# Haar-wavelet attention block: wide butterflies, a ring of three, other orders at both ends

## The diff under test

Seven things change together. (1) In slots with a tile to fuse, except `LAST` ones, ScalarE applies all four relus, two of them in place in PSUM, and VectorE makes two butterflies and two cells that are twice as wide as instructions; TensorE's order of subbands changes. (2) The ring `xre` has three buffers until the tail and the fourth buffer holds a second gate chunk. (3) Odd tiles below 21 are fused in the projection's banks. (4) In `LAST` the butterflies come ahead of `channel_max`. (5) The preparation is reordered and partly moved to ScalarE. (6) The tail's four gating slots add `x` by DMA. (7) In some slots `upper`/`lower` of the next tile come earlier.

```diff
+        gates = [sigb[:, :], xre[:, RING - 1, 0:CPX]]
-        pp = [ctx.enter_context(nc.psum_tensor(f"pp{j}", [P, 512], F32)) for j in range(4)]
+        pps = ctx.enter_context(nc.psum_tensor("pps", [P, 2048], F32))
+        pp = [pps[:, j * 512:(j + 1) * 512] for j in range(4)]
...
+        def other(k):
+            return 3 <= k < LAG and k % 2 == 1
+        def bank(k, o):
+            return (pp if other(k) else pf)[o]
         def adding(kc, i):
-            return kc + LAG < NT
+            return kc + LAG < NT or kc + LAG - NT in GATED
+        THREE = 2 * (NT - LAG)
+        home = [g % 3 for g in range(THREE)]
+        tail_homes = [3] + home[-3:]
+        home += [tail_homes[g % 4] for g in range(2 * LAG)]
+        def wide(g):
+            k = g // 2 + LAG
+            return k < NT and k % TILES != LAST
...
             def load_sig(s, c):
-                need(sp, mult_done, CT * (NCH * s.nb + c))
-                sp.dma_start(sigb[:, :], sig_dram[...]).then_inc(sigb_landed, 16)
+                need(sp, mult_done, CT * (NCH * s.nb + max(c - 1, 0)))
+                sp.dma_start(gates[c % 2], sig_dram[...]).then_inc(sigb_landed[c % 2], 16)
...
             # project
-                for n, j in enumerate((LH, LL, HH, HL)):
+                for j in (HL, HH, LL, LH) if wide(g) else (LH, LL, HH, HL):
+                    if g > 0 and wide(g - 1):
+                        if j in (HL, HH):
+                            pe.wait_ge(r_ready, relus_upto(g - 1) + (1 if j == HL else 2))
+                        else:
+                            pe.wait_ge(sd_ready, butterflies_upto(g))
...
             # relus
+                for n, j in enumerate((HL, HH, LL, LH) if wide(g) else ()):
+                    act.wait_ge(p_psum, 4 * g + 1 + n)
+                    if j in (HL, HH):
+                        need(act, sd_ready, butterflies_upto(g))
+                    nc.scalar.activation(relu[:, n, 0:n_px] if j in (HL, HH) else pp[j][:, 0:n_px],
+                                         pp[j][:, 0:n_px], ACT.Relu, bias=...).then_inc(r_ready, 1)
...
             # butterflies
+                if wide(g):
+                    dve.wait_ge(r_ready, relus_upto(g + 1))
+                    need(dve, cell_ready, 2 * g)
+                    low = pps[:, 0:1024].rearrange("p (l n) -> p l n", l=2)[:, :, 0:n_px]
+                    for c, op in enumerate((ALU.add, ALU.subtract)):
+                        to = sd[:, c, :].rearrange("p (l n) -> p l n", l=2)[:, :, 0:n_px]
+                        nc.vector.tensor_tensor(to, low, relu[:, :, 0:n_px], op).then_inc(sd_ready, 1)
+                    return
...
             # cells
+                if wide(g):
+                    rows = to.rearrange("p (y r w c) -> p r c y w", r=2, w=W2, c=2)
+                    s0, s1 = (sd[:, :, at:at + n_px].rearrange("p c (y w) -> p c y w", w=W2) for at in (0, PXM))
+                    for row, op in enumerate((ALU.add, ALU.subtract)):
+                        nc.vector.tensor_tensor(rows[:, row, :, :, :], s0, s1, op).then_inc(cell_ready, 1)
+                    return
...
             # ScalarE, preparation and slots
+            x_upper(0, 0)
+            for o in range(CT):
+                act.wait_ge(scale_ready, 1)
+                act.wait_ge(fh_ready, 4 * (o + 1))
+                nc.scalar.activation(fh[:, o, :, :], fh[:, o, :, :], ACT.Copy, scale=t1[:, 2, o:o + 1]
+                                     ).then_inc(fhs_ready, 1)
...
+                if s.load_next and other(s.k) != other(s.k + 1):
+                    x_upper(s.k + 1, 1)
                 if s.a:
...                     # relus of the fusion's banks
-                if s.load_next:
+                if s.load_next and other(s.k) == other(s.k + 1):
                     x_upper(s.k + 1, 1)
...
             # VectorE, preparation and slots
+            dve.wait_ge(w_landed, 16)
+            haar(0)                      # sums and differences of unscaled weights
...                                      # the batch norm's factors, as before
+            scale_and_bias(v1, slice(0, CT))
+            haar(1)
+            x_lower(0, 0)
...
+                early = s.c and wide(2 * s.kc)
+                if s.c_next and not s.next_is_first and early:
+                    lower(s.kn)
...
                     gate(s, GATED[s.phase][0])
+                if ahead:
+                    butterflies(s, 0)
+                    cells(s, 0)
+                    if s.c_next:
+                        lower(s.kn)
                 if s.a:
                     channel_max(s)
```

More of the change, by code:

```diff
@@ L226, in haar_block @@
         sig_stored = sem("sig_stored")
-        sigb_landed = sem("sigb_landed")
+        sigb_landed = [sem(f"sigb_landed{p}") for p in range(2)]
         last_landed = [sem(f"last_landed{h}") for h in range(2)]
@@ L253, in haar_block, with before @@
         LAST = LAG - TILES
+        def other(k):
+            return 3 <= k < LAG and k % 2 == 1
+        def before(k):
+            return max((j for j in range(max(k - 3, 0), k) if other(j) == other(k)), default=-1)
+        def bank(k, o):
+            return (pp if other(k) else pf)[o]
         def need(eng, s, value):
@@ L281, in span_of, with turns @@
             return block, block * GROUP, (FIRST[t] + ROWS[t]) * W2 - block * GROUP
+        THREE = 2 * (NT - LAG)
+        home = [g % 3 for g in range(THREE)]
+        tail_homes = [3] + home[-3:]
+        home += [tail_homes[g % 4] for g in range(2 * LAG)]
+        def turns(g):
+            return sum(home[n] == home[g] for n in range(g))
         def uses(g, by_dma):
-            return sum(adding(*divmod(n, 2)) == by_dma for n in range(g % RING, g + 1, RING))
+            return sum(home[n] == home[g] and adding(*divmod(n, 2)) == by_dma for n in range(g + 1))
         def pooled(kc):
@@ L298, in wait_lower, with relus_upto, butterflies_upto @@
                 eng.wait_ge(lo_pool, kc + LAG - NT)
+        def wide(g):
+            k = g // 2 + LAG
+            return k < NT and k % TILES != LAST
+        def relus_upto(g):
+            return sum(4 if wide(n) else 2 for n in range(g))
+        def butterflies_upto(g):
+            return sum(2 if wide(n) else 4 for n in range(g))
         block = ctx.enter_context(nc.Block())
@@ L360, in body @@
                     load_residual(s.kn, 0)
-                if s.phase in GATED and s.a:
-                    load_sig(s, GATED[s.phase][1])
+                if s.phase in GATED and s.a and GATED[s.phase][1] + 1 < NCH:
+                    load_sig(s, GATED[s.phase][1] + 1)
                 if s.load_second:
@@ L396, in _ @@
             for p in range(RING):
-                sp.wait_ge(stored[p], 16 * len(range(p, 2 * NT, RING)))
+                sp.wait_ge(stored[p], 16 * home.count(p))
         @block.gpsimd
@@ L443, in sum_x @@
                     part_of = slice(n * px_of(kc), (n + 1) * px_of(kc))
-                    x = xre[:, g % RING, part_of]
+                    x = xre[:, home[g], part_of]
                     ins = nc.gpsimd.tensor_tensor(x, x, cell[:, g % 2, part_of], ALU.add)
@@ L457, in body @@
                     channel_sum(s)
+                if s.c_next and not s.next_is_first and pooled(s.kn) and not s.a:
+                    lower(s.kn)
                 if s.c and adding(s.kc, 0):
@@ L473, in _ @@
             pe.transpose(pm[:, 0:5 * (CT + NB)], vrows, ident[0:5 * (CT + NB), 0:5 * (CT + NB)]).then_inc(v_psum, 1)
[L474 to L477, removed]
+            for o in range(CT):
+                pe.wait_ge(fhs_ready, o + 1)
+                for q in range(4):
+                    for i in range(CT):
                         mm = pe.transpose(pp[q][:, (i * CT + o) * P:(i * CT + o + 1) * P],
                                           fh[:, o, q, i * P:(i + 1) * P], ident[:, :])
-                mm.then_inc(wf_psum, 1)
+                    if o == CT - 1:
+                        mm.then_inc(wf_psum, 1)
             def prepare_late():
@@ L523, in fusion @@
             def fusion(s, i):
+                if s.k == 3 and i == 0:
+                    pe.wait_ge(wplo_ready, 4)
                 n_px = px_of(s.k)
@@ L530, in fusion @@
                         excite_channels(s)
+                    if s.k == 0 and i == 0:
+                        pe.wait_ge(wflo_ready, q + 1)
                     for o in range(CT):
-                        if i == 0 and q == 0:
-                            need(pe, f_ready, CT * (s.k - 1) + o + 1)
+                        if i == 0 and q == 0 and before(s.k) >= 0:
+                            pe.wait_ge(f_ready, CT * before(s.k) + o + 1)
                         for m, (w, v) in enumerate(((wf_hi, xh), (wf_lo, xh), (wf_hi, xl))):
-                            mm = pe.matmul(pf[o][:, 0:n_px].rearrange("p (y w) -> p y w", w=W2),
+                            mm = pe.matmul(bank(s.k, o)[:, 0:n_px].rearrange("p (y w) -> p y w", w=W2),
```

(74 more changed lines are left out.)

96 lines of the change are left out of this document (44 added, 52 removed).

## What the kernel has to compute

```python
ll, lh, hl, hh = haar_dwt(x)                       # sums/differences of each 2x2 block, times 0.5
fused = relu(bn1(conv1x1(cat(ll, lh, hl, hh), fusion_w, fusion_b)))      # 1024 -> 256 channels
sp_in = cat(mean over channels, max over channels)
spatial_out = sigmoid(conv7x7(sp_in, sa_w)) * fused
ch_map = sigmoid(mlp(mean over pixels) + mlp(max over pixels))           # of spatial_out
projected = relu(bn2(conv1x1(ch_map * spatial_out, proj_w, proj_b)))     # 256 -> 1024 channels
ll, lh, hl, hh = split(projected)
out = haar_idwt(ll, lh, hl, hh) + x
# haar_idwt: a=(ll+lh+hl+hh)/2, b=(ll+lh-hl-hh)/2, c=(ll-lh+hl-hh)/2, d=(ll-lh-hl+hh)/2
```

## Where the time went without the edit

| | |
|---|---|
| time, median of 3 (lowest to highest) | 2432.77 us (2432.01 to 2437.65) |
| the profiled execution | 2437.94 us, span 2436.1 us |
| TensorE busy, matmuls | 2318.6 us, 95% |
| VectorE busy | 2146.2 us, 88% |
| ScalarE busy | 1088.8 us, 45% |
| GpSimd busy | 524.1 us, 22% |
| DMA | 271 GB/s on average |
| accumulating DMA of x, issue to landing | 9.6 us |
| store of 960 KB, issue to landing | 5.7 us |

### Profiler output for the unedited kernel

How to read it: one execution, slowest core, us unless ns; L and a number is a source line. 1 busy time by engine, 2 the same in 40 slices (tenths; PEclk the granted TensorE clock), 3 DMA queues, 4 the chain that set the end, 5 groups by cost and what they waited for, 6 DMA issues and landing times. The chain is left out here.

```text
span 2436.1 us, 30288 instructions
## 1 busy us (share of the span) xinstructions
PE 2318.6 (95%) x11109; PEld 2046.7 (84%) x11109; DVE 2146.2 (88%) x2774; ACT 1088.8 (45%) x1441; POOL 524.1 (22%) x491
## 2 busy tenths in 40 slices
PE   6999999999999999999999999999999999997897
PEld 5787789888898888988898888989789888885786
DVE  6877889898889988899888998889989898889898
ACT  3445544454444544455343544445444453434432
POOL 0111111111111111111111111111111111147899
PEclk9999999999999999999999999999999999998999
DMA  4455699999999999999999999999999999997798
GB/s 161 159 180 194 189 281 297 279 301 267 284 280 289 284 276 268 293 286 294 271 281 275 300 269 277 294 277 282 287 269 294 281 293 276 275 278 264 277 346 318
DMA packets 112616, 660.54 MB, mean 271 GB/s; under 512 B 17682, under 2 KB 18772, under 8 KB 112212
## 3 DMA queue, kind: packets, MB, share of 16 engines
q1 hardware_dynamic: 86260, 488.21, 52.4%
q0 software_dynamic: 26208, 170.41, 37.8%
HBM read 448.24 MB, written 210.33 MB: 270 GB/s over the span
## 5 line engine op out<-in xcount | busy, mean ns | idle before, releaser
L511 PE MATMUL pp<-y_hi,wp_hi 128*128 128x480 f32 (+1 forms) x1792 | 679.0, 379 | 62.3 <-DVE sd L821 49.6
L535 PE MATMUL pfs<-x_hi,wf_hi 128*128 128x480 f32 (+1 forms) x1792 | 668.7, 373 | 17.8 <-DVE x_lo L775 14.7
L511 PE MATMUL pp<-y_lo,wp_hi 128*128 128x480 f32 (+1 forms) x1792 | 673.0, 376 | 0.0
L511 PE MATMUL pp<-y_hi,wp_lo 128*128 128x480 f32 (+1 forms) x1792 | 671.2, 375 | 0.0
L535 PE MATMUL pfs<-x_lo,wf_hi 128*128 128x480 f32 (+1 forms) x1792 | 665.0, 371 | 0.0
L535 PE MATMUL pfs<-x_hi,wf_lo 128*128 128x480 f32 (+1 forms) x1792 | 664.8, 371 | 0.0
L598 ACT ACTIVATE x_hi<-xin 128x1920 fp32r<-128x1920 f32 (+1 forms) x224 | 419.5, 1873 | 476.2 <-PE pfs L535 471.7
L775 DVE TENSOR_TENSOR x_lo<-xin,x_hi 128x1920 fp32r<-128x1920 f32 (+1 forms) x224 | 461.6, 2061 | 169.3 <-ACT x_hi L598 169.3
L626 ACT ACTIVATE relu<-pp,t 128x480 f32<-128x480 f32 (+1 forms) x448 | 287.2, 641 | 396.7 <-PE pp L511 373.0
L427 POOL DMA_DIRECT2D xre<-in_x_dram x182 | 159.9, 879 | 1380.7 <-DVE xre L838 1380.7
L511 PEld LDWEIGHTS pp<-y_hi,wp_hi 128*128 128x128 f32 x1792 | 342.8, 191 | 117.3 <-DVE sd L821 60.4
(11 more groups left out here) (94 smaller groups left out, 1236.3 us busy)
## 6 DMA issues: line engine op xcount, KB each, us to landing
xin<-in_x_dram SPq DMA_DIRECT2D x160, 960.0 KB, 7.4
out_dram<-xre SPq DMA_DIRECT2D x160, 960.0 KB, 5.7
xre<-in_x_dram POOLq DMA_DIRECT2D x130, 960.0 KB, 9.6
xin<-in_x_dram SPq DMA_DIRECT2D x64, 800.0 KB, 7.4
out_dram<-xre SPq DMA_DIRECT2D x64, 800.0 KB, 5.3
xre<-in_x_dram POOLq DMA_DIRECT2D x52, 800.0 KB, 9.6
xre<-in_x_dram SPq DMA_DIRECT2D x30, 960.0 KB, 7.2
sigb<-sig_scratch SPq DMA_DIRECT2D x56, 400.0 KB, 8.0
```

What stands on the lines that cost most here:

```text
L511: mm = pe.matmul(pp[j][:, 0:n_px], w[:, kt, cols], y[:, s.pc, kt, 0:n_px], start=(kt == 0 and m == 0), stop=(kt == CT - 1 and m == 2))
L535: mm = pe.matmul(pf[o][:, 0:n_px].rearrange("p (y w) -> p y w", w=W2), w[:, i, q, o * P:(o + 1) * P], v[:, q % 2, :, q // 2, :], start=(i ...
```

## Expected

The prediction took TensorE to set the pace over most of the run and VectorE to bind the tail's gating slots; its terms, 6 + 8 + 15 + 8 = 37 us, gave 2396 us, range 2372 to 2422.

## On the chip

The kernel now needs 1.1% less time.

The kernel after takes 2409.03 us (median of 4, 2406.62 to 2412.4), the kernel before beside it 2435.0 us (2432.01 to 2437.65): ratio 0.9886, 95% interval 0.9862 to 0.9909, or 26.0 us less. The profiled execution spans 2406.5 us, against 2436.1.

What follows compares the result with a forecast made beforehand.

Steps and rivals of the forecast that it cites:

- Preparation: Before the first fusion: Haar sums before the scale, ScalarE scaling and early splitting start fusion about 6 us sooner.
- First 21 slots: Fusion waits 10.9 us for x_lo; two sets of banks let the split go first, saving 8 us.
- Middle: Projections wait 29.9 us for butterflies; wide butterflies, LAST reordered and chunks loaded ahead remove half: 15 us.
- Tail: Gating slots, bound by VectorE: moving GpSimd's sums to DMA brings back about 9 us, 8 us after slower additions.
- The ring of three: xre, three buffers until the tail: over 10 us added to additions and stores makes cells wait; about 2455 us, slower 0.07.

## Review

### Why the prediction was right in its total and wrong in its parts

The time forecast was 2396 us (2372 to 2422), the time measured 2409.03 us, ratio 0.9886 (0.9862 to 0.9909). The direction and the range held; of the 37 us forecast 26 came.

**The main cause of the gain** is the order of VectorE's work in the `LAST` slot, the one slot in fourteen that computes the channel gate: the first butterflies and cells come ahead of the channel maximum there. Then come the earlier start and the second gate chunk; the wide butterflies are not among them. On a kernel with narrow butterflies, y_lo behind them and the rest of the change (2391.8 us, ratio 0.9797), putting back `LAST`'s old order alone gave 2413.4 us (0.989), and putting back one chunk buffer alone 2401.1 us (0.9848). On the whole change, the old preparation alone gave 2420.3 us (0.9929). `LAST`'s order wasn't undone on the whole change itself.

**The main cause of the shortfall** is the early place of y_lo: moved back behind the butterflies it gave 2392.2 us (0.9798), 17 us less by the medians than the change as it stands and 21 by the ratios. That alone is more than the missing 11 us, and GpSimd's order in the tail cost another 6 (2403.0 us, 0.9843, when the low part goes ahead of the sum).

**Preparation, forecast 6 us: right mechanism, too small.** Fusion starts at 17.86 us, not at 27.48: 9.6 us, and with the old preparation put back the kernel took 10 us longer.

**First 21 slots, forecast 8 us: wrong.** The step was that two sets of banks let ScalarE split x first and so remove 8 of TensorE's 10.9 us of waits for x_lo. From the first matmul to the first channel gate the time went from 241.2 to 239.1 us, which is within the scatter of kernels that do the same work there (239.1 to 242.4), and with the old preparation and the new banks it was 241.2 again. What failed is the reading of the 10.9 us: 4.79 us of them are the wait ahead of the first fusion matmul, which the preparation had already been credited with. The other 6.1 us didn't go: 7.6 us of waits for x_lo are left after.

**Middle, forecast 15 us: the size came out by luck, the mechanism was wrong.** The six images between the first channel gate and the last but one fell by 15.2 us. The step said that two wide butterflies free 1.2 us of VectorE per slot, and that this, with `LAST` reordered and chunks loaded ahead, halves TensorE's waits. Three parts of it failed.

First, the saving was a little smaller: four butterflies of 0.69 us overlap and take 2.62 us from start to start, two wide ones 2.25, and with the cells the wide form saves 0.5 us a half, 1.0 a slot. Second, the change spent it: VectorE's busy time for one image is 258.7 to 263.6 us before and 258.7 to 261.8 after, because y_lo rose from 142.2 to 214.9 us over the run in its new place behind x_lo, where it meets GpSimd's channel sum; this move was priced at nothing. Third, where the saving is kept it buys little: with y_lo behind the butterflies the wide form leaves VectorE some 12.6 us less work in an image and shortens the six images by 5.3 us in all, while the stretch to the last channel gate, in which the wide form ends, is 9.9 us longer. The kernel without the wide form and with y_lo behind the butterflies takes 2391.8 us, the one with the wide form and y_lo there 2392.2.

TensorE's waits for butterflies in the six images fell from 28.1 to 20.6 us, a quarter and not half. The rest of the 15.2 us is mostly the clock: the granted clock, 0.99 in five of the six images before, is 1.00 in all six after, with six stretches at 0.50 before and none after. Such a stretch cost 1.4 us where its matmuls were counted, so six make an estimated 8 us. What removed them was the order of `LAST` (19.8 us in the six images, with narrow butterflies) and the second chunk (6.2 to 11.4 us), and the early y_lo took 16.1 us back.

By the Trainium skill (SBUF — State Buffer, "Who interferes with whom"), a VectorE instruction with two SBUF inputs and a GpSimd instruction that reads SBUF use one port in turns, and the second to issue waits for the first to finish. The traces agree: y_lo reads `fused` and `y_hi` in SBUF and grows by 0.96 us a pair, a little less than one channel sum of 1.22 us, while the butterflies of the kernel before read one operand in PSUM and took 0.71 us beside the sum as without it.

**Tail, forecast 8 us: price right, a new wait missed, 2.7 us net.** Gate multiplies fell from 1676 and 1494 ns to 985 and 987, which is 9.6 us for sixteen, and the stretch up to the last channel gate from 254.3 to 244.8 us. The forecast allowed 1 us for slower additions. In fact the stretch behind it grew from 170.4 to 177.2 us. The first GpSimd sum behind the gating slots needs a buffer through which an addition and a store must pass before its residual is loaded; the load lands at 2235.4 us, GpSimd idles 11.6 us, the next tile's low part stands behind the sum, and TensorE stops for 10.4 us. With the low part ahead of the sum TensorE still stops for 4.0 us, and the last stretch takes 171.2 us; with the additions by GpSimd again 170.5, but 255.3 ahead of it.

**The ring of three, the forecast's way to a slower kernel, did not bite.** No wait of VectorE's cells for a store is among the waits of the middle, and an addition lands after 10.4 us and a store after 6.5 (before 9.6 and 5.7), which the ring still covers. The ring of three was in every kernel after, so its own price was not measured.

### What to carry to other kernels

- Where an engine is busy nine tenths and the bound engine stops once per image at the same place, read that place in the timeline before making instructions cheaper: the order of 4 us of work in one slot in fourteen was worth more than the wide form in all the others.
- Where a wide form hands over to a narrow one, check which bank the narrow one wants first: here it was one that both wide butterflies read, and TensorE waited 2.87 us.
- When an instruction is moved, look at what GpSimd does at its new place; with two SBUF operands each pays for the other.
- A change from sums to accumulating DMAs makes the first sum behind them late, so nothing that TensorE needs should stand behind it in GpSimd's queue. And a wait must not be counted in two terms of one sum.

### What the runs showed of the hardware that was not expected

- A short stop of TensorE can cost more than its length. Behind a stop of 1.85 us matmuls of 480 columns started every 0.40 us, not every 0.22, until 858.15 us; bringing the old order of `LAST` back cost 19.8 us in six images, and only 10.3 us of that (20.9 against 10.6) are waits. The granted clock was 0.50 (1.2 GHz) between 855 and 858 us and 1.00 on both sides. Not every such stop has this behind it: in the kernel before, TensorE stopped for 1.86 us ahead of 867.12 us and the matmuls behind it started every 0.40 us, and it stopped for 1.86 us ahead of 575.75 us and they started every 0.22.
- GpSimd's addition of two SBUF operands and a pair of VectorE's scalar-tensor-tensors on SBUF operands took, run together, 1.57 and 2.30 us, apart 1.22 and 1.34. Narrow butterflies of 480 elements that read one operand in PSUM took 0.71 us beside the same sum and behind it.
